# Bilinear corners added in pairs on VectorE, and dense row loads for the convolution beside the gathers

### What is the reference?

```python
# layer 1: offsets and a mask from a 3x3 convolution, bilinear sampling at 9 taps
y0, x0 = jnp.floor(py), jnp.floor(px)
ly, lx = py - y0, px - x0
sampled = gather(y0i, x0i, (1 - ly) * (1 - lx)) + gather(y0i, x0i + 1, (1 - ly) * lx) \
        + gather(y0i + 1, x0i, ly * (1 - lx)) + gather(y0i + 1, x0i + 1, ly * lx)
sampled = sampled * mask[:, None]
out = jnp.einsum('bckhw,ock->bohw', sampled, weight.reshape(O, C, KK))
# layer 2: a 3x3 convolution of the normalised image, plus the image itself
x = x + conv(_gn(x), w) + b
```

### Which lines change?

VectorE multiplies the gathered corners in place, then adds upper and lower corner into a half-size buffer, and releases the row after the add. TensorE sums two terms for each tap. The convolution's rows are loaded into a dense buffer `cvd`, from which ScalarE normalises into the padded `cvx`, and the residual is read from `cvd` rather than loaded again.

```diff
-        sm = sb("dc_s", [128, 2, 4, KK + 1, C])
+        sm = sb("dc_s", [128, 2, 2, KK + 1, C])
+        cvd = sb("dc_cvd", [128, 2, 6, W])
...
-                        sp.dma_start(cvx[64 * half:64 * half + 64, s, :, 1:W + 1],
-                                     x2[bass.ds(b - 1, 1), :, bass.ds(4 * g + half, 6), :].rearrange("o c h w -> (o c) h w")
+                        sp.dma_start(cvd[64 * half:64 * half + 64, s, :, :].rearrange("c h w -> c (h w)"),
+                                     x2[bass.ds(b - 1, 1), :, bass.ds(4 * g + half, 6), :].rearrange("o c h w -> (o c) (h w)")
                                      ).then_inc(cv_in[s], 16)
-                    sp.dma_start(raw[64:128, s, :], x2[bass.ds(b - 1, 1), :, bass.ds(4 * g + 1, 4), :]
-                                 .rearrange("o c h w -> (o c) (h w)")).then_inc(craw_in[s], 16)
...
-                        t = nc.scalar.activation(cvx[:, s, :, 1:W + 1], cvx[:, s, :, 1:W + 1], ACT.Identity, bias=gsh2[:, b - 1:b],
+                        t = nc.scalar.activation(cvx[:, s, :, 1:W + 1], cvd[:, s, :, :], ACT.Identity, bias=gsh2[:, b - 1:b],
...
                         for j in range(5):
-                            for a in range(4):
+                            for a in range(2):
                                 t = nc.tensor.matmul(ps[:, j, 128 * r:128 * r + 128],
                                                      sm[:, r % 2, a, 2 * j:2 * j + 2, :].rearrange("p k c -> p (k c)"),
-                                                     env.ident[:, :], start=(a == 0), stop=(a == 4 - 1))
+                                                     env.ident[:, :], start=(a == 0), stop=(a == 2 - 1))
...
                     for r in range(4):
                         dve.wait_ge(row_in[r], (n + 1) * 16 * KK)
+                        w = wt[:, s, r, :, :].rearrange("p k (a o) -> p k a o", o=1).broadcast_to([128, KK, 4, C])
+                        c.run(nc.vector.tensor_tensor(gt[:, r, :, :, :], gt[:, r, :, :, :], w, ALU.mult))
                         if r < 2:
                             dve.wait_ge(turned[r + 2], n)
                         else:
                             dve.wait_ge(turned[r - 2], n + 1)
-                        w = wt[:, s, r, :, :].rearrange("p k (a o) -> p k a o", o=1).broadcast_to([128, KK, 4, C])
-                        nc.vector.tensor_tensor(sm[:, r % 2, :, 0:KK, :].rearrange("p a k c -> p k a c"), gt[:, r, :, :, :], w,
-                                                ALU.mult).then_inc(sampled[r], 1)
+                        h = gt[:, r, :, :, :].rearrange("p k (x y) c -> p k x y c", y=2)
+                        nc.vector.tensor_tensor(sm[:, r % 2, :, 0:KK, :].rearrange("p x k c -> p x k c"), h[:, :, :, 0, :], h[:, :, :, 1, :],
+                                                ALU.add).then_inc(sampled[r], 1)
...
-                        dve.wait_ge(craw_in[s], (k - s) * 8 + 16)
+                        dve.wait_ge(cv_in[s], (k - s) * 16 + 32)
                         dve.wait_ge(cv_st[s], (k - s) * 8)
                         nc.vector.scalar_tensor_tensor(out=xo[64:128, s, :], in0=po[64:128, :], scalar=bias[64:128, 0:1],
-                                                       in1=raw[64:128, s, :], op0=ALU.add, op1=ALU.add).then_inc(cv_out, 1)
+                                                       in1=cvd[64:128, s, 0:4, :].rearrange("p h w -> p (h w)"),
+                                                       op0=ALU.add, op1=ALU.add).then_inc(cv_out, 1)
```

More of the change, by code:

```diff
@@ L1317, in deformable @@
     cv_in = [env.sem("cv_rows_loaded0"), env.sem("cv_rows_loaded1")]
-    craw_in = [env.sem("cv_raw_loaded0"), env.sem("cv_raw_loaded1")]
     cv_st = [env.sem("x3_stored0"), env.sem("x3_stored1")]
@@ L1344, in deformable @@
         idx = sb("dc_idx", [128, 2, 4, KK], I32)
-        raw, xo = sb("dc_raw", [128, 2, 512]), sb("dc_xo", [128, 2, 512])
+        raw, xo = sb("dc_raw", [64, 2, 512]), sb("dc_xo", [128, 2, 512])
         now = sb("dc_now", [128, 2, 6])
@@ L1627, in _ @@
             start = c.n
-            PARAM, CONSUME = 15, 0
+            PARAM, CONSUME = 15, 4
             def normalise(b):
@@ L1675, in consume @@
                     n = b * G + g
+                    ahead = min(n + 2, B * G) if isinstance(n, int) else n + 2
+                    c = Steps(dve, link, start + ahead * PARAM + n * CONSUME)
                     for r in range(4):
                         dve.wait_ge(row_in[r], (n + 1) * 16 * KK)
+                        w = wt[:, s, r, :, :].rearrange("p k (a o) -> p k a o", o=1).broadcast_to([128, KK, 4, C])
+                        c.run(nc.vector.tensor_tensor(gt[:, r, :, :, :], gt[:, r, :, :, :], w, ALU.mult))
                         if r < 2:
@@ L1681, in consume @@
                             dve.wait_ge(turned[r - 2], n + 1)
-                        w = wt[:, s, r, :, :].rearrange("p k (a o) -> p k a o", o=1).broadcast_to([128, KK, 4, C])
-                        nc.vector.tensor_tensor(sm[:, r % 2, :, 0:KK, :].rearrange("p a k c -> p k a c"), gt[:, r, :, :, :], w,
-                                                ALU.mult).then_inc(sampled[r], 1)
+                        h = gt[:, r, :, :, :].rearrange("p k (x y) c -> p k x y c", y=2)
+                        nc.vector.tensor_tensor(sm[:, r % 2, :, 0:KK, :].rearrange("p x k c -> p k x c"), h[:, :, :, 0, :], h[:, :, :, 1, :],
+                                                ALU.add).then_inc(sampled[r], 1)
+                    assert c.n == CONSUME
                     if b:
```

### What does the profiler show before the change?

The page is one execution under the profiler, slowest core; times in us unless marked ns, Lnnn a source line. Parts: engine busy times, 40 slices in busy tenths (PEclk is TensorE's granted clock), DMA queues, the critical chain, the costliest instruction groups (busy, mean ns, idle before and its releaser), DMA issues. The chain is left out here.

```text
span 19539.7 us, 232669 instructions
## 1 busy us (share of the span) xinstructions
PE 13229.3 (68%) x80920; PEld 7411.9 (38%) x80920; DVE 9251.2 (47%) x14967; ACT 5540.5 (28%) x7926; POOL 8565.2 (44%) x8027
## 2 busy tenths in 40 slices
PE   5553588888402555566666666656666899999999
PEld 2551244455202434444444444444443233333333
DVE  4557777777532212222222222222222577777777
ACT  1113444444200000000000000000000577777776
POOL 0113200000112444454554455544543577777777
PEclk9555565656555777777777777777777999999999
DMA  4004333333395222333334333332223202120201
GB/s 96 27 27 97 68 57 56 57 56 56 105 206 132 81 75 82 84 102 92 93 94 105 89 95 94 102 90 83 82 81 81 41 20 46 22 46 20 46 20 30
DMA packets 1399386, 1433.29 MB, mean 73 GB/s; under 512 B 517616, under 2 KB 1143296, under 8 KB 1386304
## 3 DMA queue, kind: packets, MB, share of 16 engines
q1 hardware_dynamic: 1106560, 768.60, 18.6%
q0 software_dynamic: 221184, 604.27, 10.7%
q10 hardware_dynamic: 70976, 50.83, 0.8%
HBM read 1062.04 MB, written 277.23 MB: 69 GB/s over the span
## 5 line engine op out<-in xcount | busy, mean ns | idle before, releaser
L1486 POOL DMA_INDIRECT dc_g<-corners,dc_idx x4608 | 4368.3, 948 | 1445.9 <-issue 1444.7
L1584 PE MATMUL dc_ps<-ident,dc_s 128*128 128x128 f32 x20480 | 3327.9, 322 | 2418.4 <-issue 1618.1
L1584 PEld LDWEIGHTS dc_ps<-ident,dc_s 128*128 128x128 f32 x20480 | 3088.2, 234 | 2708.8 <-issue 2596.8
L2156 POOL TENSOR_TENSOR df_sq<-df_sq 128x512 f32<-128x512 f32 x1920 | 2515.6, 1323 | 1242.2 <-ACT df_sq L2104 1197.9
L1683 DVE TENSOR_TENSOR dc_s<-dc_g,dc_pt 128x2304 f32<-128x2304 f32 x512 | 1296.4, 2553 | 2872.2 <-remote 2234.0
L2251 DVE SCALAR_TENSOR_TENSOR df_pr<-df_pk,vecs,df_h 128x512 f32<-128x512 f32 x2880 | 2095.8, 744 | 609.4 <-PE df_pk L2045 348.0
L2104 ACT ACTIVATE df_sq<-df_pk,vecs 128x512 f32<-128x512 f32 x2880 | 1934.7, 685 | 965.6 <-DVE df_pr L2251 943.0
L1536 ACT ACTIVATE dc_st<-dc_ps 128x512 f32<-128x512 f32 x640 | 327.1, 609 | 6480.3 <-remote 3752.0
L1703 DVE TENSOR_TENSOR dc_xo<-dc_po,dc_raw 64x512 f32<-64x512 f32 x128 | 87.4, 683 | 3185.4 <-remote 2040.8
L2042 PE MATMUL df_pk<-df_t,df_wp 64*128 64x512 f32 x3840 | 1355.9, 641 | 204.2 <-ACT df_sq L2104 153.7
L1484 POOL TENSOR_TENSOR dc_gate<-dc_gate 1x1 f32<-1x1 f32 x256 | 46.8, 183 | 3115.6 <-DVE dc_s L1683 2888.0
(11 more groups left out here) (295 smaller groups left out, 17380.6 us busy)
## 6 DMA issues: line engine op xcount, KB each, us to landing
df_h<-df_h SPq DMA_DIRECT2D x160, 512.0 KB, 7.1
dc_g<-corners,dc_idx POOLq DMA_INDIRECT x4608
corners<-dc_xt SPq DMA_DIRECT2D x90, 512.0 KB
at_a<-y SPq DMA_DIRECT2D x192, 192.0 KB
dc_cvx<-x SPq DMA_DIRECT2D x192, 192.0 KB
dc_xp<-x SPq DMA_DIRECT2D x32, 1024.0 KB
dc_raw<-x SPq DMA_DIRECT2D x224, 128.0 KB
x<-dc_xo SPq DMA_DIRECT2D x224, 128.0 KB, 2.3
```

Of the source, the lines that this page charges most:

```text
L1486: nc.gpsimd.indirect_dma_start(gt[:, r, k, :, :].rearrange("p a c -> p (a c)"), None, image, bass.IndirectOffsetOnAxis(ap=idx[:, s, r, k:k ...
L1584: t = nc.tensor.matmul(ps[:, j, 128 * r:128 * r + 128], sm[:, r % 2, a, 2 * j:2 * j + 2, :].rearrange("p k c -> p (k c)"), env.ident[:, :] ...
L2156: nc.gpsimd.tensor_tensor(a, a, sq[:, (KK * n + other) % RING, :], ALU.add).then_inc(nadded, 1)
```

### How fast was the old version?

| what | value |
|---|---|
| time, median of 3 | 19338.21 us (19275.56 to 19446.33) |
| the profiled execution | 19541.76 us (span 19539.7 us) |
| PE busy | 13229.3 us, 68% |
| DVE busy | 9251.2 us, 47% |
| POOL busy | 8565.2 us, 44% |
| ACT busy | 5540.5 us, 28% |
| L1486 POOL gathers x4608 | 4368.3 us, 948 ns each |
| L1584 PE transposes x20480 | 3327.9 us |
| L1683 DVE multiplies x512 | 1296.4 us, 2553 ns each |

### What did the forecast say?

In the deformable stage, neither VectorE nor TensorE was full; late instructions during gather issue were blamed. Terms 2.8 - 3.8 - 1.1 = -2.1 us per group, -270 us over 128, gave 19,070 us, range 18,500 to 19,800.

### Did it help?

New time over old: 1.0117, so slower.

The kernel after took 19604.68 us (median of 10 runs, 19528.77 to 19676.97), the kernel before 19385.4 us (10 runs, 19275.56 to 19482.94). The ratio is 1.0117, with a 95% interval of 1.0089 to 1.0145: slower by 219 us. The profiled execution took 19667.85 us (span 19665.9 us), 126 us more than that of the kernel before.

What follows compares the result with a forecast made beforehand.

Steps and rivals of the forecast that it cites:

- The adds ahead of the first gate cost 2.8 us: Pause before a group's first gathers: adds for rows 0 and 1, 1.4 us each, lengthen it by 2.8 us.
- The pause in the middle of a group loses 3.8 us: 5.5 us pause before the second eighteen gathers: halved transposing matmuls bring VectorE to row 3 sooner, saving 3.8 us on average.
- Long groups lose 1.1 us: Groups longer than the usual 66.0 us, where the thin matmul stretch lasts longer: their 2.2 us mean excess halves, saving 1.1 us.
- Nothing else moves: Each group: only three terms were summed; dense loads and the dropped second load, in the long pause, counted as 0.
- symptom: Around the second pause: single matmuls and VectorE's 19.1 us idleness were read as instructions arriving late while gathers are issued.
- slower case: VectorE held until gathers are issued; second pause grows 2.8 us, long groups gain 1.1 us: about 19,910 us; slower chance 0.30.

### Why was the prediction wrong?

The forecast was 19,070 us and faster, from three terms for each group of four rows and the unspoken fourth, that nothing else moves. The change made the kernel slower, 19,605 us against 19,385.

1. *The adds ahead of the first gate cost 2.8 us.* Right for the adds. One add took 1.358 us; from the indices to the gate it is 8.1 us after and was 5.4 us before (10016.06 to 10024.20, 10020.00 to 10025.42). But the pause before a group grew by 5.1 us even where ScalarE's copies of the sums started before the last gather, as in image 0 (from the last gather to the gate, medians 14.7 and 19.8 us): ScalarE also took the offset convolution's result 5.8 us after the last gather's record, not 3.5.
2. *The pause in the middle of a group loses 3.8 us.* Right in direction and better than forecast: from a mean of 5.2 us to 0.4 us. The reason was wrong in part. The forecast took it that fewer matmuls bring this about; with the matmuls doubled back the pause stayed at 0.3 us in images 1 to 3. VectorE's new order is enough: the gate opens later, and the multiply no longer waits for TensorE. Whether the halved matmuls alone would do it was not tried.
3. *Long groups lose 1.1 us.* They are gone only in image 0, where the pause before a group went from 22.0 to 19.7 us in spite of term 1. In images 1 to 3, 62 of 93 groups took over 70 us, where 17 had before. The forecast took long groups for ones in which a thin stretch of matmuls lasts longer; nearly all of them (28 of 31 before, 57 of 62 after) are groups in which ScalarE's copies of the sums started after the last gather. There were 17 such among the 95 of images 1 to 3 before, and 58 after.
4. *Nothing else moves.* This is the step that failed. It missed what the middle pause had been good for. The sum counted 5.5 us of standing gathers as waste; it was also time in which TensorE's signals and matmuls got through.

**The main cause of the loss:** in images 1 to 3 the signal that TensorE gives after the sums of row 3, the last of a group, and for which ScalarE's five copies out of PSUM wait, gets through a median of 34.8 us after the matmul's recorded end, in 58 of 95 groups only after the last gather. Before, the gathers stopped in the middle of every group, the copies started at 10064.45 in a group of image 1 whose gathers ended at 10076.68, and tap matmuls and the next offset convolution ran beside the second eighteen gathers. After, the thirty-six gathers run without a stop, in a group of image 1 the signal stands for 35.3 us (10036.95 to 10072.21, with the last gather over at 10070.07), and those three pieces fall into the pause before the next group, which grew from a mean of 18.2 to 27.1 us; 2.7 us of that are the adds. Over all four images that pause grew by 6.1 us for each group, the one in the middle lost 4.8 us, and the gathers themselves took 0.3 us more (two batches, 22.25 to 22.42 us each): +1.6 us, times 128 is some 210 us, against 219 measured.

Two runs show it as a cause. With the ordinary convolution moved from behind row 1 to behind row 3, and nothing else changed, row 3's last matmul ends 2.5 us earlier, the copies start 2.2 us after it, and the kernel took 19,033 us, 572 us less. With the gathers held in mid-group until the copies are made, it took 18,520 us, 1,085 us less, though GpSimd does the same work and waits for more. In 78 of the 95 groups of that run TensorE's own matmuls for row 3 came only after the gathers had stopped, so it shows the worth of the stop for all of TensorE's work, and not for the signal alone. The dense loads alone, without the new arithmetic, left the time nearly where it was (ratio 1.0022, 0.9998 to 1.0045).

TensorE's clock does not account for the loss. Of twelve executions of the kernel after, seven had a mean granted clock of 0.725 to 0.731 and took 19,621 us on average, five had 0.776 to 0.779 and took 19,626 us; the kernel with the held gathers had 0.736 to 0.79.

The forecast also misread the symptom. It took the single matmuls and VectorE's 19 us of idleness for instructions arriving late. No packet of the two instruction queues is in either trace, before or after, between 9,900 and 10,300 us. In the kernel before, VectorE's row 3 stood at its wait for TensorE's row 1, whose last matmul ended at 10033.7 by its record while the semaphore's update is recorded at 10050.94. The Trainium skill, "Perfetto Trace Analysis", section "Tensor Engine Instruction (MATMUL, LD_WEIGHTS)", says that a matmul's end in the profile is computed from its size, and that the semaphore is pushed only once PSUM has acknowledged the bytes. The trace agrees as far as the two lie apart, 17 us here and 35 us in the kernel after; whether PSUM's acknowledgement is what came late, no run shows. So a modelled end at the right time was no proof that the next engine could have gone on.

The forecast's slower case (19,910 us) had VectorE held until the gathers were issued. Its terms were also added up wrongly: 2.8, 2.8 and 1.1 us make 6.7 us for a group and about 20,200 us, not 4.5 us and 19,910. VectorE was not held; its row 3 add was done by 10031.7, inside the first batch. The slower end came through ScalarE's wait for TensorE, which no part of the forecast named.

### What carries over to other kernels?

Before counting as waste a pause on the engine that feeds a loop, list what other engines get done in it, and ask where each goes when the pause closes. Where an engine's wait ends at the moment a stream of transfers stops, and not when its producer's record ends, compare the semaphore's update with that record; then give the signal that most work depends on early in the stream, or stop the stream for it on purpose. Look at images or phases that differ in one thing: here the one image without the second convolution had gained 5.5 us for each group while the others lost, and the mean hid both.

### What did the runs show of the hardware?

- While GpSimd's gathers ran, updates of semaphores by TensorE came late, and of the updates that the traces hold (many beside the gathers are missing) nearly only those: in the kernels before and after, updates by VectorE, ScalarE and GpSimd were recorded at a median of 0.01 us after the instruction's end, inside and outside the gathers. TensorE's for row 3 came a median of 34 to 36 us after the matmul's recorded end in each of images 1 to 3 of the kernel after, and 2.1 us in image 0; outside gathers TensorE's median was 0.01 us as well. The update record and the waiting engine's start agree (10072.19 and 10072.21), so the wait was real.
- Not every signal beside gathers is late. With the ordinary convolution behind row 3, row 3's matmul ended 10.0 us after the gate and its signal came 2.2 us late; with the convolution behind row 1 it ended 12.8 us after the gate and came 35.3 us late. With more matmuls (the kernel before) row 1's ended 8.3 us after the gate and its signal was 17 us late. Whether the time since the gathers' start or the number of matmuls since then decides was not tried. Nor was it shown whether the matmul itself or only its signal is late, or whether GpSimd's issuing or the transfers cause it.
- TensorE beside gathers can fall to one matmul record in 1.4 to 2.8 us, where 0.12 us is its pace otherwise (forty in 4.73 us); with four matmuls for each tap instead of two this lasts until the gathers end, and the kernel took 969 us more.
